# A three-block transformer kernel: when the weight copies of the expert tiles are issued, and where four of the row updates behind the first expert pass are placed

**Profile.** How to read it: one execution, slowest core, us unless ns; L and a number is a source line. 1 busy time by engine, 2 the same in 40 slices (tenths; PEclk the granted TensorE clock), 3 DMA queues, 4 the chain that set the end, 5 groups by cost and what they waited for, 6 DMA issues and landing times.

```text
span 235.9 us, 4395 instructions
## 1 busy us (share of the span) xinstructions
PE 197.2 (84%) x1429; PEld 163.0 (69%) x1429; DVE 118.0 (50%) x462; ACT 115.6 (49%) x311; POOL 119.8 (51%) x192
## 2 busy tenths in 40 slices
PE   5998489999999863989698999888969999999600
PEld 2854189999998552967454587764429999999500
DVE  5679412222256362956789679657921222224311
ACT  2800035556666475696869545551005665556300
POOL 7842577753667883522207225220277755547560
PEclk9979979999999999799999999999957999999955
DMA  6899497898831110000000001021168777762351
GB/s 183 253 370 336 139 370 254 267 325 263 291 98 49 47 35 11 0 0 3 1 0 3 1 0 44 17 74 44 47 205 303 252 257 229 255 229 81 95 166 53
DMA packets 32680, 33.32 MB, mean 141 GB/s; under 512 B 4113, under 2 KB 24369, under 8 KB 32657
## 3 DMA queue, kind: packets, MB, share of 16 engines
q1 hardware_dynamic: 28048, 26.87, 33.5%
q0 software_dynamic: 2496, 5.12, 9.4%
q10 hardware_dynamic: 2112, 1.05, 1.5%
HBM read 11.69 MB, written 6.16 MB: 76 GB/s over the span
## 4 chain that ended last, share of the span: by engine, by line
PE 60%; POOL 12%; DVE 8%; ACT 7%; issue 5%; DMA 5%; POOLq 1%; DVEq 0%
PE bank L755 16%; PE bank L767 15%; PE bank L886 6%; POOL xnT L491 6%; PE bank L670 6%; PE bank L877 5%; DMA Xg<-xn_scratch,srcu 3%; POOL rstd L439 3%; PE bank L695 3%; PE bank L748 2%; PE bank L736 2%; PE bank L684 2%; ACT h L575 1%; ACT h L603 1%; DMA xnT<-slot_scratch,posu 1%
## 5 line engine op out<-in xcount | busy, mean ns | idle before, releaser
L536 ACT ACTIVATE hT<-bank,ewc_own 128x128 f32<-128x128 f32 x184 | 52.6, 369 | 68.1 <-PE bank L755 65.8
L472 POOL DMA_INDIRECT Xg<-xn_scratch,srcu x46 | 44.0, 956 | 27.6 <-PE bank L748 12.7
L755 PE MATMUL bank<-xT,ewc_own 128*128 128x128 f32 x368 | 51.8, 287 | 0.1
L767 PE MATMUL bank<-ew,hT 128*128 x368 | 49.3, 277 | 0.9 <-ACT hT L536 0.9
L755 PEld LDWEIGHTS bank<-xT,ewc_own 128*128 128x128 f32 x368 | 47.9, 203 | 0.3 <-issue 0.3
L767 PEld LDWEIGHTS bank<-ew,hT 128*128 128x128 f32 x368 | 45.4, 194 | 1.3 <-issue 1.3
L1067 DVE TENSOR_TENSOR ysb<-bank,ewc_own 128x128 f32<-128x128 f32 x46 | 13.4, 291 | 60.6 <-PE bank L767 57.8
L491 POOL DMA_INDIRECT xnT<-slot_scratch,posu x32 | 31.4, 980 | 17.9 <-issue 9.1
L670 PE MATMUL bank<-ones_bf 128*128 128x512 bf16 x88 | 26.6, 436 | 4.5 <-POOL ident L388 2.6
L419 POOL TENSOR_SCALAR vin<-mv 128x4 f32<-128x4 f32 x16 | 3.1, 196 | 45.1 <-DVE mv L960 43.4
L1062 DVE COPY xT<-bank 128x128 f32<-128x128 f32 x46 | 13.0, 282 | 11.5 <-PE bank L748 11.5
(11 more groups left out here) (156 smaller groups left out, 280.4 us busy)
## 6 DMA issues: line engine op xcount, KB each, us to landing
ewc_own<-ew SPq DMA_DIRECT2D x46, 322.0 KB, 3.8
slot_scratch<-ysb SPq DMA_DIRECT2D x46, 64.0 KB
ew<-in_L_ffn_W_dram SPq DMA_DIRECT2D x1, 2048.0 KB, 11.8
ew<-in_L_ffn_W_dram SPq DMA_DIRECT2D x8, 256.0 KB, 7.7
x<-in_L_attn_x_dram SPq DMA_DIRECT2D x4, 256.0 KB, 3.5
xn_scratch<-xn ACTq DMA_DIRECT2D x4, 256.0 KB, 6.7
xn_scratch<-xn SPq DMA_DIRECT2D x4, 256.0 KB, 2.3
out_dram<-x SPq DMA_DIRECT2D x4, 256.0 KB, 2.6
```

Source lines behind the costliest of these rows:

```text
L472: g.indirect_dma_start(out=Xg[:, k % UNROLL, :], out_offset=None, in_=xn_scr, in_offset=bass.IndirectOffsetOnAxis(ap=srcu[:, k:k + 1], axis=0)
L536: last = A(hT[:, t.slot, c * P:(c + 1) * P], bank[2 + t.parity][:, c * P:(c + 1) * P], ACT.Relu, bias=ewc[t.ahead][:, B1_AT + c:B1_AT + c ...
L755: last = mm(bank[2 + t.parity][:, c * P:(c + 1) * P], ewc[t.ahead][:, c * P:(c + 1) * P], xT[:, t.slot, :], start=True, stop=True)
L767: last = mm(bank[4 + t.parity][:, 0:D], hT[:, t.slot, c * P:(c + 1) * P], ew[:, bass.ds(e[k], 1), W2_AT + c * D:W2_AT + (c + 1) * D].squee ...
```

**Timings so far.**

| | before |
|---|---|
| median of 3 runs | 237.71 us (237.65 to 239.25) |
| profiled execution, its own time | 237.65 us |
| its span in the trace | 235.9 us |
| TensorE matmul busy | 197.2 us, 84% |
| VectorE / ScalarE / GpSimd busy | 118.0 / 115.6 / 119.8 us |
| first expert pass, first to last up or down product | 30.6 to 76.7 us |
| second expert pass begins its products | 175.8 us |

**Reference program.**

```python
x = x + 0.5 * moe(layernorm(x))                     # top-1 of 8 experts, 128 -> 512 -> 128, relu, biases, gated
x = x + attn(layernorm(x))                          # attn: LN with g1, b1; 16 heads of linear attention (elu + 1);
                                                    # LN with g2, b2; 128 -> 512, gelu looked up in 256 steps, -> 128
x = x + 0.5 * moe(layernorm(x))                     # the same experts again
```

**Patch.** It does three things. SyncE's wait ahead of the weight copies, on the turn of a slot tile some places earlier, goes from tile 3 on; in its place stands one wait ahead of tile 2, for the list of gather sources. The four small loads of the layer norms' scales and shifts (`gb`) move from ahead of the first pass into it, behind the copies for tiles 14 to 17. Of the updates of `x` behind the first pass, those of tiles 0 and 1 go from slot tile 17 to 18, those of tiles 2 and 3 from 18 to 19, and those of tiles 4 to 7 from 20 and 21 to behind the whole pass and behind the normalised tiles 2 and 3 of group 0 (`h1`). The second pass keeps its places.

```diff
-BACK = [{17: (0, 1), 18: (2, 3), 20: (4, 5), 21: (6, 7)}, {18: (0, 1), 19: (2, 3), 21: (4, 5), 22: (6, 7)}]
+BACK = [{18: (0, 1), 19: (2, 3)}, {18: (0, 1), 19: (2, 3), 21: (4, 5), 22: (6, 7)}]
 UNROLL = 8
 RING = 4
-FIRST = 3
-LEAD = 4
+FIRST = 2
...
-            for j, v in enumerate((g1_d, b1_d, g2_d, b2_d)):
-                sp.dma_start(gb[:, j:j + 1], v.rearrange("(d a) -> d a", a=1)).then_inc(w_in, 16)
+            attention_weights += [(gb[:, j:j + 1], v.rearrange("(d a) -> d a", a=1))
+                                  for j, v in enumerate((g1_d, b1_d, g2_d, b2_d))]
...
                 for k in range(NT):
                     t = Tile(k)
-                    if k >= FIRST:
-                        sp.wait_ge(xg_T, m * NT + max(1, k - LEAD))
+                    if k == FIRST:
+                        sp.wait_ge(src_ready, m + 1)
                     if k >= UNROLL:
                         sp.wait_ge(y_ready, m * NT + 1 + k - UNROLL)
                         store_slots(k - UNROLL)
...
             last.then_inc(h1_half_ready, 1)
+            take_back(0, (4, 5))
+            take_back(0, (6, 7))
             begin(1)
             phi_k(0)
             begin(2)
```

**Effect.** Run time went up by 1.3%.

| | before | changed |
|---|---|---|
| median | 237.93 us (237.65 to 239.25, 4 runs) | 241.26 us (239.82 to 242.23, 4 runs) |
| ratio to before | | 1.0127, interval 1.0089 to 1.0166 |
| profiled execution, own time and span | 237.65 us, 235.9 us | 242.04 us, 240.3 us |

The kernel became slower by 1.3%, about 3.0 us. The profiled execution of the changed kernel lies at the slow end of its runs, and its span is 4.4 us longer. The four runs of the kernel before are few: its later runs, beside the experiments, had medians of 239.07 us (31 runs) and 238.72 us (13 runs).

What follows compares the result with a forecast made beforehand. TensorE was taken to bound the expert passes and GpSimd's list the stretch behind the first. From 237.7 us, 1.9 us for later updates and 0.6 us for copies gave 240.2 us, within 238.3 to 242.0.

Steps and rivals of the forecast that it cites:

- GpSimd's list is the limit behind the first pass, and its start moves by 1.9 us.: Behind the first pass: group 0's statistics end at 72.9 us instead of 70.93, so GpSimd's list starts 1.9 us later.
- Nothing in the list can be done sooner, so all 1.9 us go on the end.: GpSimd's normalisers and gathers behind the first pass: the late start adds its full 1.9 us to the kernel's end.
- Taking tiles 4 to 7 out of the pass gives nothing back.: First pass: moving these updates behind it was claimed to save 0 us.
- The statistics of group 1 still come in time.: Behind the first pass: GpSimd reaches the statistics of tiles 4 to 7 only after four gathers, so no wait.
- The released copies bring no gain: Starts of both passes: TensorE waits for the second gather; earlier copies cost an estimated 0.2 to 0.6 us per pass.
- Three copies already overlap the second gather, so five more add little.: Pass starts: three copies overlap that gather before the change; all eight under way add only 0.2 to 0.6 us per pass.
- The strongest way to the other side: Copies finish before the second gather, perhaps 0.8 us sooner per pass; fewer VectorE updates hide part of 1.9 us: about 237.2 us.

**Why the prediction was right in its direction and near in its size.**

The measured outcome is 241.26 us, 1.0127 times before (1.0089 to 1.0166), where 240.2 us was forecast, with 238.3 to 242.0 as its range. **The main cause of the slowdown is that the statistics of token group 0 come one slot tile later in the first expert pass, so GpSimd starts its fixed list of normalisers and gathers 1.9 us later.** With all updates of `x` moved and nothing else changed, the kernel took 1.0082 times before (1.0048 to 1.0117), some 2.0 us (its median lay 1.2 us higher); with only the updates of group 0 moved one slot tile, 1.0081 times (1.0046 to 1.0115; 2.2 us by the medians). The smaller cause is the released copies: with the updates put back and the copies and small loads left as changed, the kernel took 1.0073 times before (1.0027 to 1.0119). Whole times alone would not say which cause is larger, as these intervals overlap; the traces do, with 1.23 us for the updates against some 0.5 us for the copies in the second pass.

- *GpSimd's list is the limit behind the first pass, and its start moves by 1.9 us.* Right. In the changed kernel GpSimd begins 0.1 us behind group 0's last aggregate, and 3.0 us later in the trace than before: 1.1 us from what lies ahead of slot tile 18 and 1.9 us from the placement.
- *Nothing in the list can be done sooner, so all 1.9 us go on the end.* This step was too large. From slot tile 18's output to the third normaliser's `shift` the changed kernel needs 22.66 us against 21.43 us, so 1.23 us arrive. The rest of the chain passes on what it is given: from that `shift` to the second routing's tile list the time is the same 74.8 to 74.9 us in five of eight traces, and 76.4 to 76.5 us in the three in which TensorE's clock fell on the way.
- *Taking tiles 4 to 7 out of the pass gives nothing back.* Wrong. With group 0 later and tiles 4 to 7 left in the pass the same stretch took 23.29 us, the full 1.9 us more; with them moved behind the pass too, 22.68 us. They give back 0.6 us. Without the four updates beside it GpSimd is 0.18 us faster through its shift and four gathers, and so begins its next `rstd` 0.04 us ahead of VectorE's `phik` and not 0.14 us behind it, which makes that operation 1.70 us long and not 2.11. In the changed kernel it begins 0.07 us ahead (82.78 and 82.85 us) and takes 1.68 us. In the kernel before, the collision was with GpSimd's `shift`, which started 0.03 us behind `phik` and took 0.73 us; in the changed kernel it takes 0.20 us. Of these lengthened operations the Trainium skill, SBUF — State Buffer, "SBUF: two separate sides", states that VectorE and GpSimd share a port pair under an exclusive lock: of a VectorE operation with two SBUF inputs and a GpSimd operation that reads SBUF, the one that starts first holds the pair and the other fully blocks. For `shift` the trace agrees: 81.67 + 0.73 = 82.40 us is 0.07 us behind the end of `phik` at 82.33 us. For `rstd` it agrees in part only, and the measurements decide. Where `rstd` began 0.14 us behind `phik` it lost 0.41 us, with 0.55 us of `phik` to go; and where `rstd` began first, `phik` was not held up: it took its usual 0.69 us in the middle of the 1.68 us of `rstd`. So what these traces show is that the GpSimd operation loses time when it is the second; why `phik` loses none is open.
- *The statistics of group 1 still come in time.* Right in the full change: they end at 81.19 us and GpSimd asks for them at 81.92 us. It is right only because GpSimd is late: with tiles 4 to 7 behind the pass and group 0 left in its place, GpSimd waited 1.21 us for them, and the kernel came out at 1.0016 times before (0.9977 to 1.0055).
- *The released copies bring nothing and cost 0.2 to 0.6 us in each pass.* Right in direction. From the second routing's tile list to the end, kernels with eight copies released took 70.85 to 71.24 us and those with two or three 70.38 to 70.69 us, about 0.5 us between the means (70.99 and 70.53 us), one trace each. The second gather itself grew by more, from 3.54 to 3.71 us to 4.31 to 4.71 us. In the first pass it grew from 3.62 to 3.79 us to 4.16 us or 4.17 us once the small loads were moved. Whether that half microsecond reaches the end of the first pass is not shown: the stretch from the sources to slot tile 18's output spreads over 1.6 us, all of it ahead of the first output, and of the kernels compared at the same granted clock one pair shows the half microsecond (11.48 us against 10.96) and another doesn't (12.48 against 12.52). The kernel with the copies released and nothing else changed measured 1.0055 (1.0007 to 1.0104).
- *Three copies already overlap the second gather, so five more add little.* The step missed, though its price came out near. With two copies in place of three the gather took 3.57 us in pass 2, as against 3.56 us before, so the first three add nothing that shows. What counts is how many copies are issued ahead of the gather: with five it took 4.16 to 4.71 us in all five cases, with one to three 3.54 to 3.79 us in all eleven, also where seven more followed behind it (3.71 us). The Trainium skill, DMA: Bandwidth & Descriptors, "Queues, rings and completion order", says that each DMA engine takes its queues in turn, packet by packet. By that, copies that are through cost nothing and copies still queued take a turn between the gather's packets. The longer gathers behind five copies agree with the second half. The first half is not shown: in the first pass of the kernel before, the third copy was issued at 27.14 us and landed at 31.53 us, beside the second gather from 26.69 to 30.31 us, and that gather was as short as the others.
- *The strongest way to the other side:* the copies would be through before the second gather, and fewer updates would hide a part of the 1.9 us. The first half did not happen, the second did, through the missed collision with `phik` and not through an earlier group 0: 0.6 us. Since some 0.1 us of timing decides whether the two collide, that gain is in good part chance.

The parts seen in the traces, 1.2 us for the updates, 0.5 us for the copies in pass 2 and at most 0.5 us in pass 1, make 1.7 to 2.2 us. The measured ratio means 3.0 us, with an interval from 2.1 to 4.0 us. What lies between stays open. Two things bear on it. Against the later and larger samples of the kernel before (medians of 239.07 us and 238.72 us) the 241.26 us are only 2.2 to 2.5 us more. And TensorE's clock was lower: over 21 executions of the changed kernel its mean in an execution had a median of 0.926, over 29 of the kernel before 0.933. Why the change should move it was not tried. What 0.007 of it goes with can be estimated from 31 executions of the kernel before: two with a mean of 0.919 took 240.35 and 240.38 us, the six with 0.939 to 0.941 had a median of 238.06 us, so some 0.8 us. The 4.4 us of the two profiled spans are larger than either because the changed kernel's trace also caught a slow stretch of 1.6 us and a start that was 0.6 us later.

So the forecast was near in its size partly by luck. Its direction and both its causes were right, but its 1.9 us for the updates was 0.7 us too large by the traces, and the measured 3.0 us hold 0.8 to 1.3 us more than the parts seen in the traces, which it did not foresee. The two errors offset each other.

**What to carry to other kernels.**

Where one engine works through a fixed list and is the limit, the time of the first item's input counts. Here 1.9 us of lateness came out as 1.9 us when nothing else was changed, and as 1.2 us when other work was moved out of the way too. The input of a later item may slip as far as the engine is from asking for it. Before moving work off an instruction stream, look for which engine waits on it next and when. And a throttle that looks idle, here three copies released early and the rest held until TensorE had its first tile, can be what keeps a short, urgent transfer clear of long, patient ones. TensorE did not wait for the copies it held back: ahead of the products that read them it sat idle for 0.1 us in all in the kernel before.

**What the runs showed of the hardware.**

A GpSimd gather's issue is lengthened by VectorE too. In the changed kernel it takes 1.44 us where it begins 0.07 us behind `phiq`, and 0.94 us for the next. In seven of the eight traces a gather begins 0.07 or 0.08 us behind `phiq`, and each takes 1.43 or 1.44 us:

```profile
87.50 0.69 DVE L1147 SCALAR_TENSOR_TENSOR phiq<-eq,rq 128x512 f32<-128x512 f32 x1 [1.57 <-ACT rq L596]
87.57 1.44 POOL L490 DMA_INDIRECT xnT<-slot_scratch,posu  x1 [0.30 <-issue]
```

TensorE's clock fell in three of eight traces, of three different kernels, 0.2 to 1.1 us after 32 products of the attention's second layer had begun. In one of the three the updates were as before, in another the copies. The 32 products took 3.81 us in the other traces and 5.44 us in these. The windows (us, busy of each engine, PEclk, DMA share, GB/s) show these products in the kernel before and in the changed one: the clock averages 1.00, all at 2.4 GHz, and 0.69, part of it at 1.2 GHz.

```profile
150.68:154.49 3.81, 3.81 (x34) 3.81 (x35) 1.18 (x7) 1.40 (x4) 1.45 (x3) 1.00 0.26 73
```

```profile
153.02:158.46 5.44, 5.44 (x34) 5.44 (x35) 1.18 (x7) 1.40 (x4) 1.45 (x3) 0.69 0.18 51
```

What TensorE did just before does not tell the two apart. With the updates alone it was busy for 0.34, 0.98 and 0.75 us of the three microseconds from 151 us on, and the clock stayed at 2.4 GHz; with the copies and small loads it was busy for 0.34, 0.97 and 0.75 us of the three from 150 us on, and the clock fell in the last of them.

One trace of each of two kernels can therefore differ by 1.6 us in a stretch whose program neither of them changed, more than half of what was to be explained here. Whether one kernel shows both values was not seen, as each has one trace. Cutting the traces at common marks, over several kernels, is what told it apart.
